# A graph network kernel: the comparison row goes from PSUM to SBUF, and its bank joins the product banks

## What was changed

The row of numbers lies in SBUF, as bf16 in a tile of its own, and the comparisons read it there; the copy to PSUM and its semaphore go. Bank 2 becomes the third product bank of the first stage and the fifth of the second, and the two waits for a bank follow the number of banks. Some small rows of the tile `single` move to another partition.

```diff
+        iota_row = sb("iota_row", [P, P], BF16)
...
-        single = sb("single", [33, TILES + 7 + len(GROUPS) + LOAD], F32)
+        single = sb("single", [33, TILES + 7], F32)
...
-        PRODUCTS = [[0, 1], [0, 1, 3, 6]]
+        PRODUCTS = [[0, 1, 2], [0, 1, 3, 6, 2]]
...
-        ps_iota = banks[2][:, 0:P]
...
-            iota = onehot.rearrange("p a b -> p (a b)")[:, 0:P]
-            pool.iota(iota, [[1, P]], base=0, channel_multiplier=0,
+            pool.iota(iota_row[:, :], [[1, P]], base=0, channel_multiplier=0,
...
# multiply_group
-                pe.wait_ge(added, A0 + BASE[layer] + opened[layer][max(g - 1, 0)])
+                pe.wait_ge(added, A0 + BASE[layer] + opened[layer][max(g + 1 - len(PRODUCTS[0]), 0)])
...
# the loop of the second stage, the last argument of multiply
-                                 BODY * c + (A0 + BASE[layer] + i + 1 - 4))
+                                 BODY * c + (A0 + BASE[layer] + i + 1 - len(PRODUCTS[1])))
...
-            dve.wait_ge(s_iota, 1)
-            dve.tensor_copy(ps_iota[:, :], onehot.rearrange("p a b -> p (a b)")[:, 0:P]).then_inc(s_iota_ps, 1)
...
# make_onehots
-                                         ps_iota[:, None, 0:COLS].broadcast_to((P, BATCH, COLS)),
+                                         iota_row[:, None, 0:COLS].broadcast_to((P, BATCH, COLS)),
...
# spot_tiles
-                                  ps_iota[:, None, :].broadcast_to((P, many, P)),
+                                  iota_row[:, None, :].broadcast_to((P, many, P)),
```

More of the change, by code:

```diff
@@ L159, in gnn_resnorm @@
         ident = sb("ident", [P, P], F32)
-        single = sb("single", [33, TILES + 7 + len(GROUPS) + LOAD], F32)
+        single = sb("single", [33, TILES + 7], F32)
         offset_row = single[0:1, 0:TILES + 7].bitcast(I32)
-        window_row = single[0:1, TILES + 7:TILES + 7 + len(GROUPS)].bitcast(I32)
-        window_end = single[0:1, TILES + 7 + len(GROUPS):TILES + 7 + len(GROUPS) + LOAD].bitcast(I32)
-        ones = single[32:33, D:D + P]
+        ones = single[32:33, 0:P]
+        window_row = single[32:33, P:P + len(GROUPS)].bitcast(I32)
+        window_end = single[32:33, P + len(GROUPS):P + len(GROUPS) + LOAD].bitcast(I32)
         ident_ones = ident[0:NODES + 1, 0:NODES]
@@ L238, in gnn_resnorm @@
         s_iota = sem("s_iota")
-        s_iota_ps = sem("s_iota_ps")
         s_count_to = sem("s_count_to")
@@ L979, in _ @@
             stage(key_col, key_now, 0, 1, 1).then_inc(keyed, 1)
-            dve.wait_ge(s_iota_ps, 1)
+            dve.wait_ge(s_iota, 1)
             dve.wait_ge(s_row, 2)
@@ L1075, in load_group_offsets @@
                 half, w = g // LOAD % 2, QUAD * QUADS[layer] + g
-                dve.reg_load(offs[half * LOAD:(half + 1) * LOAD], single[0:1, TILES + 7 + w:TILES + 7 + w + LOAD].bitcast(I32))
+                dve.reg_load(offs[half * LOAD:(half + 1) * LOAD], single[32:33, P + w:P + w + LOAD].bitcast(I32))
             def load_quad_offsets(layer, p):
@@ L1162, in general @@
                         dve.sem_clear(x_dve)
-                        dve.tensor_scalar(onehot[:, 0, :], ps_iota[:, 0:COLS], shift[:, 0:1], key_gen[:, 0:1],
+                        dve.tensor_scalar(onehot[:, 0, :], iota_row[:, 0:COLS], shift[:, 0:1], key_gen[:, 0:1],
                                           ALU.add, ALU.is_equal).then_inc(x_hot, 1)
```

## What the kernel has to compute

```python
def _rgcn_layer(x, W, self_w, b, src, dst, edge_type, num_nodes):
    xW = jnp.einsum('ni,rio->rno', x, W)
    msg = xW[edge_type, src]
    agg = jax.ops.segment_sum(msg, dst, num_segments=num_nodes)
    return agg + x @ self_w + b
...
h = jax.nn.relu(_rgcn_layer(x, W1, self_w1, b1, src, dst, edge_type, N_NODES))
out = _rgcn_layer(h, W2, self_w2, b2, src, dst, edge_type, N_NODES)
x = _layernorm(x + out, axis=-1)
```

## The kernel as it stood

| | before |
|---|---|
| time, median of 3 (lowest to highest) | 1244.76 us (1242.57 to 1245.13) |
| profiled execution: time, span | 1246.48 us, 1244.6 us |
| mean granted clock of TensorE | 0.956 |
| busy: TensorE matmul | 1149.4 us (92%) |
| busy: TensorE weight load | 1056.0 us (85%) |
| busy: GpSimd | 893.1 us (72%) |
| busy: VectorE, ScalarE | 480.8 us (39%), 476.1 us (38%) |
| the chain that ended last | TensorE 71%, DMA 4%, GpSimd 3%, VectorE 2% |

### One profiled run, no edit

How to read it: one execution, slowest core, us unless ns; L and a number is a source line. 1 busy time by engine, 2 the same in 40 slices (tenths; PEclk the granted TensorE clock), 3 DMA queues, 4 the chain that set the end, 5 groups by cost and what they waited for, 6 DMA issues and landing times.

```text
span 1244.6 us, 25119 instructions
## 1 busy us (share of the span) xinstructions
PE 1149.4 (92%) x7262; PEld 1056.0 (85%) x7263; DVE 480.8 (39%) x1347; ACT 476.1 (38%) x543; POOL 893.1 (72%) x952
## 2 busy tenths in 40 slices
PE   3998999999989999998976999999998999999998
PEld 3777888889979999988864999998997999998787
DVE  6544444455333333344425223223233333433432
ACT  5997655554345454322216100000014443432323
POOL 7676666776777767777737777777777777767775
PEclk9999899999979999998988999999996999999898
DMA  6644455555534434444427556556633444434444
GB/s 172 233 134 141 140 155 161 165 171 168 157 107 126 120 116 127 120 119 121 118 72 244 170 169 209 191 169 215 196 106 111 123 125 121 127 113 126 117 116 131
DMA packets 77851, 181.12 MB, mean 146 GB/s; under 512 B 16487, under 2 KB 38597, under 8 KB 77788
## 3 DMA queue, kind: packets, MB, share of 16 engines
q0 software_dynamic: 44400, 121.30, 33.4%
q1 hardware_dynamic: 33388, 59.00, 14.0%
HBM read 157.42 MB, written 22.81 MB: 145 GB/s over the span
## 4 chain that ended last, share of the span: by engine, by line
PE 71%; DMA 4%; issue 4%; POOL 3%; DVE 2%; ACT 1%; DVEq 1%; POOLq 0%; ACTq 0%
PE bank L577 22%; PE bank L590 15%; PE bank L634 15%; PE bank L603 11%; POOL rows L443 3%; DMA rows<-hidden,src_now 3%; PE bank L552 3%; PE bank L615 2%; PE bank L558 1%; PE bank L704 1%; PE bank L546 1%; DVE sums L1090 1%; DVE sums L1032 1%; ACT sums L806 1%; DMA rows<-in_x_dram,src_now 0%
## 5 line engine op out<-in xcount | busy, mean ns | idle before, releaser
L443 POOL DMA_INDIRECT rows<-in_x_dram,src_now x470 | 445.2, 947 | 176.1 <-issue 107.3
L443 POOL DMA_INDIRECT rows<-hidden,src_now x455 | 430.3, 946 | 146.3 <-issue 110.6
L1032 DVE TENSOR_TENSOR sums<-sums,bank 128x192 f32 x682 | 240.2, 352 | 573.8 <-PE bank L603 253.3
L634 PE MATMUL bank<-sums 128*128 128x192 f32 (+1 forms) x1600 | 308.2, 331 | 3.3 <-DVE sums L1090 3.1
L577 PE MATMUL bank<-weights,packed 128*125 128x256 f32 x1216 | 305.3, 390 | 0.2 <-ACT sums L777 0.2
L603 PE MATMUL bank<-onehot,rows 128*128 128x96 f32 x1940 | 263.7, 285 | 31.0 <-DMA rows<-hidden,src_now 20.8
L603 PEld LDWEIGHTS bank<-onehot,rows 128*128 128x128 f32 x1940 | 259.3, 202 | 37.5 <-issue 34.3
L634 PEld LDWEIGHTS bank<-sums 128*128 128x128 f32 (+1 forms) x1600 | 268.0, 192 | 21.8 <-issue 5.6
L590 PEld LDWEIGHTS bank<-onehot,rows 128*128 128x128 f32 x1760 | 242.0, 201 | 35.6 <-issue 18.0
L590 PE MATMUL bank<-onehot,rows 128*128 128x96 f32 x1760 | 243.6, 283 | 17.9 <-DVE onehot L1025 6.7
L577 PEld LDWEIGHTS bank<-weights,packed 128*125 128x125 f32 x1216 | 218.2, 192 | 25.6 <-issue 0.4
(11 more groups left out here) (98 smaller groups left out, 353.7 us busy)
## 6 DMA issues: line engine op xcount, KB each, us to landing
quad_dram<-sums SPq DMA_DIRECT2D x36, 480.0 KB, 3.3
sums<-quad_dram SPq DMA_DIRECT2D x9, 1920.0 KB, 9.0
rows<-in_x_dram,src_now POOLq DMA_INDIRECT x470
rows<-hidden,src_now POOLq DMA_INDIRECT x455
weights<-in_L_gnn_W_dram SPq DMA_DIRECT2D x16, 256.0 KB
own<-in_x_dram SPq DMA_DIRECT2D x20, 125.0 KB
hidden<-result SPq DMA_DIRECT2D x20, 125.0 KB
own<-hidden SPq DMA_DIRECT2D x20, 125.0 KB
```

The lines of the kernel that those rows point to most:

```text
L443: return pool.indirect_dma_start(out=rows[:, buf, :], out_offset=None, in_=table, in_offset=bass.IndirectOffsetOnAxis(ap=index, axis=0))
L634: mm = pe.matmul(ps_dense[:, h, :, :], dense_x[0:K, k, h * P:(h + 1) * P], quads[p % 2][0:K, :, k, :], start=k == 0, stop=k == KT - 1)
L1032: return dve.tensor_tensor(part, part, to, ALU.add)
```

## On the chip

Slower: a run takes 0.95% more time than it did.

| | before | after |
|---|---|---|
| time, median of 4 runs (lowest to highest) | 1244.95 us (1242.57 to 1245.96) | 1256.36 us (1254.80 to 1257.97) |
| ratio, 95% interval | | 1.0095 (1.0078 to 1.0113) |
| span of the profiled execution | 1244.6 us | 1256.1 us |
| granted clock of TensorE | 0.956 | 0.954 |
| busy: TensorE matmul | 1149.4 us | 1150.1 us |

The kernel is slower by 11.4 us. TensorE's busy time grew by 0.7 us and VectorE's by 3.0 us; the one that grew most is GpSimd's, by 29.8 us. TensorE's idle time (span less busy time) went from 95.2 to 106.0 us.

The account below looks back on a forecast made before the run. The prediction took TensorE to bound the kernel where the change acts. From 1244.8 us it took off 3.3 us, about half of the 6.8 us of waits for sums, and counted nothing else: 1241.5 us, range 1233 to 1251 us.

Parts of the forecast that it names:

- That TensorE bounds the kernel: Where the change acts, TensorE was said to have no idle time in most stretches, as in one of 10 us.
- the sum: Whole kernel: 1244.8 us before, less 3.3 us of TensorE's waits for banks, gives 1241.5 us.
- That 3.3 of 6.8 us of waits for sums come back: TensorE's waits, 3.8 us in the first stage and 3.0 us in the second: about half was expected back.
- That builds and spots don't get faster in SBUF: VectorE's one-hot builds (653 ns) and spot comparisons (683 ns): no gain expected, fixed part about 150 to 160 ns.
- The named way to a slower kernel: One-hot builds with two SBUF inputs and GpSimd's gathers delay each other: about 1257 us; slower by over 0.2% had chance 0.22.
- a tenth of the 122.0 us of builds: Share of VectorE's one-hot build time supposed to come out as TensorE's waits for rows, giving about 1257 us.
- The chance of 0.22 for a slower kernel: Whole kernel slower by over 0.2%: 0.22, against 0.50 for faster by over 0.2% and 0.28 for within 0.2%.

## Review

### Why the prediction was wrong

The main cause: with the row of numbers in SBUF, a build of one-hots reads both inputs from SBUF, and a GpSimd gather that starts while such a build runs is held nearly until the build's end. The gathers grew by 29.7 us in all, a mean of 947 to 986 ns in layer 1 and of 946 to 971 ns in layer 2, and where they set the pace the kernel lost 11.4 us (1244.95 to 1256.36). Three runs show it. With the row in SBUF and the old banks the kernel took 1259.25 us, the whole loss. With the keys moved to PSUM, so that the build has one SBUF input, it took 1245.12 us, no difference from before. With only the one-hots of one stage, the first of layer 2, compared from PSUM again, it took 1253.08 us, 6.2 us less than with all of them from SBUF.

The Trainium skill states the first half of this, on the page SBUF — State Buffer, section "Who interferes with whom": a VectorE instruction with two SBUF inputs contends with a GpSimd instruction that reads SBUF. The trace agrees: up to 0.47 us were added to the 0.95 us of gathers, whose indices lie in SBUF. Section "SBUF: two separate sides" of the same page gives the shared port to whichever instruction starts first for its whole length. The trace differs there: a build that starts 0.03 us or more after a gather takes 0.66 us at most and doesn't lengthen the gather.

- **That TensorE bounds the kernel.** This is the step that failed, and so the sum put longer gathers at nothing, where they cost 11.4 us. The prediction read it from a stretch of 10 us in the last stage with no idle time on TensorE. But a gather's turn is 1.25 us, 0.95 us busy and 0.30 us of issue, and in that same stretch GpSimd is busy for 7.56 of the 10 us, which is the gathers' full pace (0.95 of every 1.25 us). The 925 turns are 1156 us of the span of 1244.6: GpSimd, which the profile shows at 72% busy, was as near the bound as TensorE. In the first stage of layer 2 TensorE was idle for 21.9 of 291.6 us, the 235 gathers take 294 us by their pace, and that stage lost 6.5 us.
- **That 3.3 of 6.8 us of waits for sums come back.** In size about right and too small to matter: they fell to 3.7 us in the trace, by 3.1 us. In time it isn't shown: the whole change took 2.9 us less than the row in SBUF alone, within overlapping intervals, and a fifth bank by itself gave a ratio of 1.0010 (0.9994 to 1.0025).
- **That builds and spots don't get faster in SBUF.** Right: 653 became 656 ns, 683 became 687 ns. But the duration on VectorE was the wrong place to look for the price of the move.
- **The named way to a slower kernel**, builds and gathers that hold each other up, at about 1257 us, is what happened, almost one-sidedly: the gathers wait, and only four of 187 builds are longer, by some 0.03 to 0.06 us. The price was guessed as a tenth of the 122.0 us of builds; that the measured 11.4 us came near it is luck, since no row carried the tenth. The chance of 0.22 for a slower kernel was too small: no row spoke against it, and the trace of the kernel before has one case of it, a gather of 1.39 us beside an instruction with all operands in SBUF. The range ended at 1251 us, below the price that the text itself gave to this case.
- **What isn't separated:** the first stage of layer 2 grew by 6.5 us. From first to last start its gathers took 293.9 us before and 300.3 us after; 4.7 us of that are longer gathers and 1.7 us longer pauses between them, one of 2.6 us in which the next gather waited for TensorE to be done with a buffer. TensorE's busy time grew there by 2.9 us, at a granted clock of 0.95 instead of 0.96. Whether the pauses come from the clock wasn't tried.

### What to carry to other kernels

Before an operand moves from PSUM to SBUF, count the SBUF inputs of the VectorE instruction that reads it: here the second one was paid for by GpSimd's gathers, and not in the instruction's own duration. Keep one of the two operands in PSUM, were it only the small one; the keys, 20 numbers a partition, were enough here. Before a rival gets a small chance, look in the trace for one case of it: the longest gather of the kernel before was one. And take an issuing engine's pace from start to start (1.25 us), not from its busy share (72%), when you ask what bounds a stage.

### What the runs showed of the hardware

- A gather that starts beside a running two-input build is lengthened by what is left of the build, less 0.12 to 0.13 us (100 of 103 gathers with over 0.15 us of a build left); one that started 0.03 us or more before the build is not lengthened by it. This looks like a read near the start of the gather, such as that of its indices, but the trace doesn't show the read itself.
- The lengthening falls in 119 of 925 gathers: the median stayed at 946 ns, while the longest of layer 2 went from 962 to 1423 ns. A look at the median alone would have found nothing.
- The effect costs time only where gathers set the pace: 9.8 us more of GpSimd in the first stage of layer 1, where gathers paused, cost nothing; 4.9 us in that of layer 2 went with 6.5 us.
